# Spreading sums of x over two chunks and moving products of TensorE in a two-layer FFN kernel

**Profile.** One profiled execution on the slowest core, in us unless ns is written; L12 is line 12 of the kernel. 1 busy time (PEld: TensorE's weight loads), 2 busy tenths in 40 slices (PEclk: granted clock), 3 DMA queues, 4 the chain that ended last, 5 costly groups with the idle time before them and its releaser, 6 DMA issues.

```text
span 1123.9 us, 13844 instructions
## 1 busy us (share of the span) xinstructions
PE 1049.8 (93%) x5412; PEld 881.8 (78%) x5416; DVE 619.3 (55%) x797; ACT 335.7 (30%) x539; POOL 106.5 (9%) x161
## 2 busy tenths in 40 slices
PE   0899999999999999999789999999999999998985
PEld 0788878778888888888678788888888888787863
DVE  8865388765646465534854433433433433555567
ACT  1432122333333242312441212212212212223544
POOL 4400000000000000000120101001001001111122
PEclk9999999999999999999999999999999999999989
DMA  2776220010101011110410211201201201221012
GB/s 103 230 246 220 87 83 1 1 57 1 56 0 56 0 52 41 64 68 1 150 48 28 85 29 56 85 28 52 88 28 53 87 28 52 88 57 47 29 57 85
DMA packets 27337, 73.78 MB, mean 66 GB/s; under 512 B 5346, under 2 KB 5538, under 8 KB 27170
## 3 DMA queue, kind: packets, MB, share of 16 engines
q1 hardware_dynamic: 21794, 49.65, 12.6%
q0 software_dynamic: 5504, 23.60, 6.9%
HBM read 66.79 MB, written 6.44 MB: 65 GB/s over the span
## 4 chain that ended last, share of the span: by engine, by line
PE 83%; DVE 9%; issue 3%; ACT 2%; DMA 2%; POOL 0%; DVEq 0%; ACTq 0%; POOLq 0%
PE ps_g L184 18%; PE ps_g L185 18%; PE ps_g L186 17%; PE ps_d L184 9%; PE ps_d L185 9%; PE ps_d L186 9%; DMA lr_raw<-in_tab_l,rows 1%; PE ps_d L978 1%; PE ps_g L1010 1%; PE ps_g L877 1%; DVE ar_lo L1941 1%; DVE acc L2080 1%; ACT a_hi L1303 1%; DVE tmp L1496 1%; DMA toep_lo<-krev_hi 0%
## 5 line engine op out<-in xcount | busy, mean ns | idle before, releaser
L184 PE MATMUL ps_g<-a_hi,gu_hi 128*128 128x512 f32 x544 | 216.8, 398 | 4.1 <-DVE a_lo L1629 2.2
L185 PE MATMUL ps_g<-a_lo,gu_hi 128*128 128x512 f32 x544 | 213.4, 392 | 0.0
L186 PE MATMUL ps_g<-a_hi,gu_lo 128*128 128x512 f32 x544 | 212.9, 391 | 0.0
L1978 DVE TENSOR_TENSOR s_act<-s_act,ps_g 128x512 f32<-128x512 f32 x44 | 30.3, 688 | 166.1 <-PE ps_g L186 164.6
L184 PEld LDWEIGHTS ps_g<-a_hi,gu_hi 128*128 128x128 f32 x544 | 102.9, 189 | 23.6 <-DVE a_lo L1629 2.3
L186 PEld LDWEIGHTS ps_g<-a_hi,gu_lo 128*128 128x128 f32 x544 | 103.0, 189 | 22.5
L185 PEld LDWEIGHTS ps_g<-a_lo,gu_hi 128*128 128x128 f32 x544 | 103.1, 190 | 18.3
L1320 ACT ACTIVATE h_hi<-s_act 128x512 fp32r<-128x512 f32 x44 | 27.8, 631 | 153.3 <-DVE s_act L1978 153.3
L184 PE MATMUL ps_d<-dn_hi,h_hi 128*128 128x512 f32 x176 | 70.8, 402 | 1.9 <-DVE h_lo L1982 1.9
L371 POOL DMA_INDIRECT lr_raw<-in_tab_l,rows x40 | 38.2, 954 | 352.2 <-PE ps_g L877 327.5
L1314 ACT ACTIVATE s_act<-ps_g 128x512 f32<-128x512 f32 x44 | 26.3, 599 | 148.3 <-PE ps_g L186 148.2
(11 more groups left out here) (313 smaller groups left out, 2250.8 us busy)
## 6 DMA issues: line engine op xcount, KB each, us to landing
raw<-in_w SPq DMA_DIRECT2D x25, 768.0 KB, 5.7
toep_hi<-krev_hi SPq DMA_DIRECT2D x12, 512.0 KB, 5.6
toep_lo<-krev_lo SPq DMA_DIRECT2D x12, 512.0 KB, 6.6
acc<-in_x_t SPq DMA_DIRECT2D x4, 1024.0 KB, 10.9
out<-x1b SPq DMA_DIRECT2D x16, 256.0 KB, 2.0
toep_lo<-krev_hi SPq DMA_DIRECT2D x4, 512.0 KB, 5.6
w_all<-in_wq SPq DMA_DIRECT2D x1, 1024.0 KB, 6.5
kept_hi<-a_hi SPq DMA_DIRECT2D x2, 512.0 KB, 8.0
```

What stands on the lines that cost most here:

```text
L184: pe.matmul(out_ap, st_hi, mv_hi, start=start, stop=False, skip_group_check=skip)
L185: pe.matmul(out_ap, st_hi, mv_lo, start=False, stop=False, skip_group_check=skip)
L186: return pe.matmul(out_ap, st_lo, mv_hi, start=False, stop=stop, skip_group_check=skip)
L1978: dve.tensor_tensor(s_act[:, f], s_act[:, f], ps_gu[U_BANK[f]], ALU.mult).then_inc(s_mul[f], 1)
```

**Starting point.**

| | before |
|---|---|
| times, three runs | 1126.76, 1120.05, 1126.62 us (median 1126.62) |
| profiled execution, its own time and span | 1125.63 us, span 1123.9 us |
| TensorE matmul busy | 1049.8 us (93%) |
| VectorE busy | 619.3 us (55%) |
| ScalarE busy | 335.7 us (30%) |
| chain that ended last | PE 83%, DVE 9%, issue 3%, ACT 2%, DMA 2% |
| reduction of w_all (VectorE, L1931) | 2.28 us, at 160.42 |
| one sum of x over 128x1024 (VectorE) | 1.22 to 1.23 us |

**Reference program.**

```python
# layer 0
g = linear_dsv3(xf, w1, w1_scale)
u = linear_dsv3(xf, w3, w3_scale)
h = jax.nn.silu(g) * u
y = linear_dsv3(h, w2, w2_scale)
...
# layer 1, per batch entry
gate = lora_add(x @ W_gate.T, x, A_gate, B_gate)
up = lora_add(x @ W_up.T, x, A_up, B_up)
act = jax.nn.silu(gate) * up
down = lora_add(act @ W_down.T, act, A_down, B_down)
...
xq = activation_quant(rms_norm(down))
y = jnp.einsum('bsd,od->bso', xq, weight_quant(W)) + b
return x + (down + jax.nn.gelu(y, approximate=False))
```

**Patch.** Three places are changed. In chunk 1, the sums of x of the first pair of tiles (T3, then T2, T4) start at tile 0 and 1, the sums T1 and T3 of the second pair are made at tile 2, and T2 and T4 of the second pair, with their high and low parts, are made in chunk 2, which is taken out of the loop on VectorE and ScalarE for this. The scaling of weights in chunk 2's first half moves to the end of that half. The reduction of w_all moves from before chunk 1 to its tile 2. Secondly, the main products of the half chunk's first tile (gate into bank 1, up into bank 0) run after the first pair of LoRA groups and before the last pair; only the low-rank rows remain behind the groups. Thirdly, in the last chunk at t = 2 the first quantised product comes after the gate of the next tile.

```diff
-                def gate_up(bank, w, f, slot, t, b_ready):
+                def gate_up_main(bank, w, f, t):
                     at = slice(t * TT, (t + 1) * TT)
                     for k in range(KB):
                         mm3(pe, bank, gu_hi[:, f, w, k], gu_lo[:, f, w, k], a_hi[:, k, at], a_lo[:, k, at],
                             start=(k == 0), stop=(k == KB - 1))
+                pair(0, False)
+                pe.wait_ge(s_wlg[1], NC0 + 1)
+                gate_up_main(ps_gu[1], 0, 1, 0)
+                with pe.Fori(1, NG // 2 - 1) as i:
+                    pair(i, False)
+                gate_up_main(ps_gu[0], 1, 1, 0)
+                pair(NG // 2 - 1, True)
+                def gate_up(bank, w, f, slot, t, b_ready):
+                    gate_up_main(bank, w, f, t)
+                    return gate_up_rows(bank, w, slot, t, b_ready)
...
-                pe.wait_ge(s_wlg[1], NC0 + 1)
-                pe.wait_ge(s_silu[0], M1)
-                half_gate(0)
-                half_up(0)
+                gate_up_rows(ps_gu[1], 0, 0, 0, 1).then_inc(s_g[1], 1)
+                gate_up_rows(ps_gu[0], 1, 0, 0, 1).then_inc(s_u[1], 1)
+                half_down_rows(0)
...
-                    if t >= 2:
-                        pe.wait_ge(e_wq, KB)
+                    if t == 3:
                         product(4 * t - 8)
-                    if t == 3:
                         product(4 * t - 7)
                     if t + 1 < NT:
                         gate_0(t + 1)
+                    if t == 2:
+                        pe.wait_ge(e_wq, KB)
+                        product(4 * t - 8)
...
 # ScalarE, chunk 2 first half
                         seeds(0, p, c, own, 1)
+                        if left:
+                            x_sum_high(T2, 1)
...
                         seeds(1, p, c, other, 1)
+                        if left:
+                            t4_high(1)
 # ScalarE, chunk 1
-                        if second and t % 2 == 0:
-                            x_sum_high(T3, t // 2)
-                            x_sum_high(T2, t // 2)
+                        if second and t == 0:
+                            x_sum_high(T3, 0)
+                            x_sum_high(T2, 0)
+                        elif second and t == 1:
+                            t1_high(0)
+                            t4_high(0)
+                        elif second and t == 2:
+                            x_sum_high(T3, 1)
                         elif second:
...
+                            t1_high(1)
 # VectorE, chunk 2 first half
+                        if left:
+                            t2_sum(1)
+                            t4_sum(1)
...
-                        if p == 0:
+                        if left:
+                            t1_low(1)
+                            x_sum_low(T3, 1)
+                            x_sum_low(T2, 1)
+                        elif p == 0:
                             weight_scales(c)
...
                         four_low(1, 1, m)
+                        if left:
+                            x_sum_low(T4, 1)
...
                         dve.tensor_tensor(x_tile(acc, ta), x_tile(acc, ta), own[:], ALU.add).then_inc(s_ev, 1)
+                        if left:
+                            weight_scales(c)
 # VectorE, chunk 1
-                                if f == 0 and t % 2 == 0:
-                                    t2_sum(t // 2)
-                                elif f == 0 and t == 1:
+                                if t == 0 and f == 0:
+                                    t3_sum(0)
+                                elif t == 0:
+                                    t2_sum(0)
+                                    x_sum_low(T3, 0)
+                                elif t == 1 and f == 0:
+                                    t4_sum(0)
+                                    x_sum_low(T2, 0)
+                                elif t == 1:
+                                    t1_low(0)
+                                elif t == 2 and f == 0:
                                     t1_sum(1)
-                                elif f == 1 and t % 2 == 0:
-                                    t4_sum(t // 2)
-                                    x_sum_low(T3, t // 2)
+                                elif t == 2:
+                                    t3_sum(1)
...
-                        if first and t == NT - 1:
-                            t3_sum(0)
...
+                        if second and t == 1:
+                            x_sum_low(T4, 0)
+                        if second and t == 2:
+                            dve.wait_ge(s_wall, 16)
+                            dve.tensor_reduce(wsum[:], w_all[:], AX.X, ALU.add, apply_absolute_value=True).then_inc(s_wsum, 1)
```

More of the change, by code:

```diff
@@ L863, in gate_up, with gate_up_rows @@
                             start=(k == 0), stop=(k == KB - 1))
+                pair(0, False)
[8 more added lines that the diff above has]
+                    return gate_up_rows(bank, w, slot, t, b_ready)
+                def gate_up_rows(bank, w, slot, t, b_ready):
                     pe.wait_ge(r_bl, b_ready)
@@ L924, in half_up, with half_down_rows @@
                     gate_up(ps_gu[0], 1, 1, t % 2, t, t + 1).then_inc(s_u[1], 1)
+                    half_down_rows(t)
+                def half_down_rows(t):
                     pe.wait_ge(q_tev, t + 1)
@@ L1147, in x_sum_high, with t1_high, t4_high @@
                     act.activation(x_sum_hi[i][:, :, p], x_sum_lo_f[i][:, :, p], ACT.Copy).then_inc(z_th, 1)
+                def t1_high(p):
+                    act.wait_ge(s_u[1], NT + 2 * p + 2)
+                    act.wait_ge(z_kept, 64)
+                    act.wait_ge(z_tf, 3 * p + 1)
+                    act.activation(tile_half(a_hi, 0, 2 * p + 1), x_sum_hi_f[T4][:, :, p], ACT.Copy).then_inc(z_th, 1)
+                def t4_high(p):
+                    act.wait_ge(z_tf, 3 * p + 3)
+                    act.wait_ge(z_tl, (3, 5)[p])
+                    act.activation(x_sum_hi[T4][:, :, p], x_sum_lo_f[T4][:, :, p], ACT.Copy).then_inc(z_th, 1)
                 def sums_high(w, c):
@@ L1168, in keep_fifth, with seven_chunk @@
                     act.activation(place, banks[:, 3], ACT.Copy).then_inc(z_m5, 1)
-                def seven_chunk(c, direct_next):
+                def seven_chunk(c, direct_next, sums_left=False):
                     for p in range(2):
@@ L1174, in seven_chunk @@
                         own, other = halves[p], halves[1 - p]
+                        left = sums_left and p == 0
                         seeds(0, p, c, own, 0)
@@ L1236, in chunk @@
                                                raw[:, f, 0:2].rearrange("p a n -> p (a n)"), ACT.Copy).then_inc(s_whg[f], 1)
-                        if second and t % 2 == 0:
-                            x_sum_high(T3, t // 2)
-                            x_sum_high(T2, t // 2)
-                        elif second:
[L1241 to L1248, removed]
+                        if second and t == 0:
[6 more added lines that the diff above has]
+                            x_sum_high(T3, 1)
+                        elif second:
+                            t1_high(1)
                         if first and t == 0:
@@ L1272, in _ @@
                 chunk(1, False, False, True)
-                with act.Fori(2, NC0 - 2) as c:
+                seven_chunk(2, False, True)
+                with act.Fori(3, NC0 - 2) as c:
                     seven_chunk(c, False)
@@ L1351, in _ @@
                 half_b_split(1)
-                gate(1, M1)
+                act.wait_ge(s_g[1], M1 + 1)
+                act.wait_ge(s_hl[1], M1)
+                act.activation(s_act[:, 1], ps_gu[1], ACT.Silu).then_inc(s_silu[1], 1)
                 for t in range(NT):
@@ L1693, in x_sum_low @@
                 def x_sum_low(i, p):
-                    dve.wait_ge(z_th, 4 * p + {T3: 1, T2: 2, T4: 4}[i])
+                    dve.wait_ge(z_th, ({T3: 1, T2: 2, T4: 4}, {T3: 5, T2: 7, T4: 8})[p][i])
                     dve.tensor_tensor(x_sum_lo[i][:, :, p], x_sum_lo_f[i][:, :, p], x_sum_hi[i][:, :, p].bitcast(F32), ALU.subtract).then_inc(z_tl, 1)
                 def t1_low(p):
-                    dve.wait_ge(z_th, 4 * p + 3)
+                    dve.wait_ge(z_th, (3, 6)[p])
                     dve.tensor_tensor(tile_half(a_lo, 0, 2 * p + 1), x_sum_hi_f[T4][:, :, p],
@@ L1823, in chunk @@
                             if second:
-                                if f == 0 and t % 2 == 0:
-                                    t2_sum(t // 2)
-                                elif f == 0 and t == 1:
+                                if t == 0 and f == 0:
[9 more added lines that the diff above has]
+                                elif t == 2 and f == 0:
                                     t1_sum(1)
-                                elif f == 1 and t % 2 == 0:
-                                    t4_sum(t // 2)
```

(12 more changed lines are left out.)

**Estimate beforehand.** The prediction took TensorE to bound the kernel, busy for 1049.8 of 1123.9 us, so only shorter pauses help. Its terms, 8 + 1 + 3.5 = 12.5 us off 1126.6, gave 1114 us, range 1107 to 1122.

**Outcome.** Change in run time: -1.2%.

The kernel with the change took 1113.48 us (median of 4 runs, 1107.34 to 1114.94) against 1126.69 us before (4 runs, 1120.05 to 1127.52). The ratio is 0.9875, 95% interval 0.9837 to 0.9914. The profiled execution took 1114.94 us, with a span of 1113.1 us.

What follows compares the result with a forecast made beforehand.

Steps and rivals of the forecast that it cites:

- Chunks 1 and 2: Chunk 1 and start of chunk 2: moving VectorE work and the reduction bounds the gain at 10.4 us; 8 taken.
- about ten operations: Chunk 1: about ten VectorE operations of the second pair of tiles go into chunk 2, where VectorE has gaps.
- two stretches of low clock: From 150 to 250 us: granted clock of 0.97 counted as 100 x 0.03, within the bound of 10.4 us.
- chunk 2 may pay about 1 us: Chunk 2: a possible cost of about 1 us, one reason for taking 8 us of the 10.4 us bound.
- The LoRA groups: LoRA groups: two product blocks fill gaps of the ar_lo waits, less the chain they used to cover; net 1 us.
- The bare chain behind the last group: Behind the last LoRA group: mask, t_hi, t_lo, b_lo, estimated at 2.8 us bare against 1.1 us of waiting before.
- The gain from the gaps: LoRA groups: two blocks of 2.8 us each should fill 3 to 4 us of the 6.9 us of ar_lo waits.
- The gate: Last chunk: the gate's main products fill the 3.8 us wait for token_b; 3.5 us taken of 5.6.
- VectorE's sum of the next rows: Last chunk: the next rows wait for this sum, the reason for taking only 3.5 of 5.6 us.
- the 1.8 us of low clock: Behind the token_b wait: about nine products at 0.43 us instead of 0.23, 1.8 us more.
- The strongest way to a slower time: Moved sums delay chunk 2's seven products and the bare LoRA chain drops the clock: about 1130 us; no separate chance given.

**Why the prediction was right in its sum and off in its terms.**

The time foreseen was 1114 us (1107 to 1122), and 1113.48 us was measured. The main cause is the change to the sums of x in chunk 1: with that part alone the kernel took 1118.58 us against 1125.64, 7 of the 13 us. Chunk 1 was paced by VectorE. In the stretch that holds it VectorE had 75.5 us of work before and 65.8 after, and the stretch went from 94.5 to 85.3 us, of which TensorE is now busy for 84.5; 2.6 us were paid back in chunk 2. The three parts, each by itself, gave ratios of 0.9938, 0.9951 and 0.9978, whose product is 0.9867; the whole gave 0.9875. They add up, within their intervals.

Between the two profiled executions alone, before and after, the three places differ by 8.3, 1.1 and 3.6 us, nearly the 8, 1 and 3.5 that were foreseen. That is in part luck: stretches of low clock fell in different places in the two. The numbers below compare traces with as many such stretches in the part compared; only for the groups the changed kernel has one more.

**Chunks 1 and 2, foreseen 8 us, measured 6.7.** The place and the mechanism were right. The prediction spoke of about ten operations that leave the chunk; they are eight. Two things inside were mis-sized. The step that counted two stretches of low clock as 100 x 0.03 = 3 us to be had back failed: the one at 165 us cost nothing. A run with the same code in chunk 1 and no low clock there took 94.53 us where the kernel before took 94.54. TensorE was waiting for VectorE anyway: at the full clock it paused once more, for 1.44 us. The stretch at 229 us cost 1.5 us: from there to the groups it took 312.49 us, and 310.97 in the run without it. And "chunk 2 may pay about 1 us" was 2.6 us: four operations of 1.2 us stood in front of the addition that TensorE needs. With them put behind it the time up to the groups was the same, since ScalarE then waited 6.7 us in its own order for the late sum and the seed behind it came late.

**Was it only the reduction?** No. With only the reduction moved, chunk 1 became 1.8 us shorter. The pause of 2.54 us at its start fell to 0.33, the one of 2.77 us at its end stayed, and one of 0.76 us grew to 1.13. What stays open is how much of the other 7.4 us needed the sums to leave the chunk, and how much a better order inside it would have brought: the 75.5 us of VectorE's work are less than the 85.7 us that TensorE needs at the full clock, and no run only reordered them.

**The LoRA groups, foreseen 1 us, measured 2.4 us** in the stretch, with the two blocks of twelve products alone. The bare chain behind the last group was estimated at 2.8 us and measured 2.89, for 1.1 before. The gain from the gaps was the term set too low: waits for ar_lo fell from 6.9 us to 1.9, 5 us and not 3 to 4. A block ended more than the wait that it filled. With the first block in place, that wait of 2.09 us was gone and the next fell from 0.61 to 0.22; with the second, waits of 0.72 and 1.77 us were gone. The clock did fall behind the bare chain, as the prediction feared, with both blocks alone and in the kernel after; the stretch was shorter all the same. With only the first block among the groups, and the other left behind them, there was no low clock and the stretch was 2.9 us shorter than before, so the second block, with the low clock behind its bare chain counted, brought nothing there.

**The gate, foreseen 3.5 us, measured 1.6 to 1.9.** The wait of 3.8 us for token_b went, and 1.63 us of waiting for VectorE's sum of the next rows came, which the prediction had named. What failed is the 1.8 us of low clock put down to this wait: in three runs that kept the wait of 3.5 to 3.8 us, the clock was full behind it and low elsewhere. These numbers are of the traces; by the whole times the gate alone (1121.99 us against 1126.61) is not told from no change.

The terms as measured, 6.7 + 2.4 + 1.6 to 1.9, make about 11 us for the 12.5 foreseen; the medians differ by 13.2 us and the two profiled spans by 10.8. Two terms were too high and one too low, so the sum was closer than its parts. How much of the rest is the clock of the single runs stays open. The strongest way to a slower time did not come about: the moved sums did hold back chunk 2, but by 2.6 us of 9.2 gained.

**What to carry to other kernels.**

Where an engine beside TensorE is nearly full in a stretch (here 88% of 50 us), several of TensorE's pauses there can have one cause. Moving one operation of 2.3 us within the stretch gave 1.8 us here and left most pauses in place; taking eight out of it, with the rest reordered, gave 9.2. Before putting moved work at the head of another stretch, see which small operation behind it the main engine needs next, and on which other engine's queue the moved result is waited for. Do not book the low clock behind a pause as a gain without a second trace: it may cost nothing, or return at another place. A filler block of products is worth its place only if the chain that it used to cover does not come out bare: in the traces here one of two blocks did as well as both.

**What the runs showed of the hardware.**

The low clock is a part of the noise that can be read. Behind some pauses TensorE ran at the lower of its two levels, 1.2 and not 2.4 GHz, with products of 512 columns 0.43 us apart and not 0.23. In the kernel before it does so from 229.97 to 233.37 us, behind the pause of 2.77 us, and then no longer:

```profile
232.51 0.63 PE L185 MATMUL ps_g<-a_lo,w_hi 128*128 128x512 f32 x1
232.94 0.60 PE L186 MATMUL ps_g<-a_hi,w_lo 128*128 128x512 f32 x1
233.37 0.41 PE L184 MATMUL ps_g<-a_hi,w_hi 128*128 128x512 f32 x1
233.62 0.40 PE L185 MATMUL ps_g<-a_lo,w_hi 128*128 128x512 f32 x1
233.86 0.40 PE L186 MATMUL ps_g<-a_hi,w_lo 128*128 128x512 f32 x1
```

The Trainium skill, "TensorE: Matmul & The Clock Gate", section "Wait — 56ns, not 53.3ns?", gives 426.7 and 215.7 ns for these; the trace agrees on the first, and shows 0.23 us for the second here.

Which pauses were followed by it changed from one execution to the next. The pause of 2.5 us at the start of chunk 1 was followed by the low clock in the trace before, and not in the kernel with the gate alone, whose code there is the same. At the end of the kernel the effect is largest. Below is the windows table for 1065 to 1113 us, first of the kernel with the sums alone and then of the kernel after, at granted clocks of 0.97 and 0.79. The columns are the stretch, its length, the busy us of PE, PEld, DVE, ACT and POOL, the granted clock, the DMA share and GB/s:

```profile
1065.00:1113.00 48.00, 30.53 (x191) 21.47 (x192) 39.13 (x53) 24.88 (x45) 11.97 (x10) 0.97 0.23 82
```

```profile
1065.00:1113.00 48.00, 33.70 (x167) 23.26 (x165) 33.91 (x50) 21.57 (x37) 10.25 (x8) 0.79 0.19 72
```

From the x rows of tile 2 to the end, which is the same code in both, the first takes 45.23 us and the second 51.44. TensorE pauses for 9.6 and 9.2 us there, so the pauses do not make the difference. The mean clock of a run goes roughly with its time: on one chip, runs of the kernel before at 0.994 and 0.990 took 1120.06 and 1119.95 us, and its runs at 0.984 took 1125.64 to 1129.26, though one at 0.983 took 1124.04. After the change, 0.994 went with 1107.34 us and 0.985 with 1114.94. At equal clock, 0.994, the change is worth 12.7 us by the times (1120.06 less 1107.34) and 11.7 us by the spans of the same two executions (1117.2 less 1105.5). It is one run each and not from the same session; the numbers lie between the 11 us of the terms and the 13.2 us of the medians.
